# Attention: low halves and the residual sum move from VectorE to GpSimd, the gated output gets two buffers

## The diff under test

GpSimd takes over both subtractions of `lo_parts` and the addition of the residual (`add_gated`); VectorE keeps the multiplication with the gate, which now goes into two buffers in turn. TensorE's waits for the bank `ps_nd` are on the multiplication instead of the addition. In GpSimd's program the addition stands after the first mask of a unit, and the subtractions stand after `rotate` and `rstd_of`, ahead of the other three masks.

```diff
@@ -150,7 +150,7 @@
         recip = sb("recip", [P, QT, HG])
         att = sb("att", [P, 2, QT, D])
         att_t = sb("att_t", [P, KC, P])
-        gated = sb("gated", [P, D])
+        gated = sb("gated", [P, 2, D])
         w_qkv = sb("w_qkv", [P, KC, 3 * D])
         w_o = sb("w_o", [P, KC, D])
         gate_a = sb("gate_a", [P, B, D])
@@ -308,6 +308,22 @@
                 q_v = q_aug[:, par, t, :].rearrange("p (h w) -> p h w", w=HW)
                 nc.gpsimd.memset(q_v[:, :, 3 * DK:3 * DK + 1], 0.0).then_inc(row_cleared, 1)
 
+            def lo_parts(T):
+                par, t = place(T)
+                pool.wait_ge(hi_done, 2 * T + 2)
+                r = rot[:, :].rearrange("p (w h d) -> p w h d", w=2, h=H)
+                q_v = q_aug[:, par, t, :].rearrange("p (h w) -> p h w", w=HW)
+                k_v = k_aug[:, :].rearrange("p (h w) -> p h w", w=HW)
+                nc.gpsimd.tensor_tensor(q_v[:, :, DK:2 * DK], r[:, 0], q_v[:, :, 0:DK], ALU.subtract).then_inc(lo_done, 1)
+                nc.gpsimd.tensor_tensor(k_v[:, :, 2 * DK:3 * DK], r[:, 1], k_v[:, :, 0:DK], ALU.subtract).then_inc(lo_done, 1)
+
+            def add_gated(X):
+                par, t = place(X)
+                if t == 0:
+                    pool.wait_ge(xr_loaded[par], 16 * (X // (2 * QT) + 1))
+                pool.wait_ge(gated_done, X + 1)
+                nc.gpsimd.tensor_tensor(xr[:, par, t, :], xr[:, par, t, :], gated[:, X % 2, :], ALU.add).then_inc(x1_done, 1)
+
             def clear_future(U, kb):
 
                 pool.wait_ge(exp_done, NSHOT * U + EXP_UPTO[kb])
@@ -343,17 +359,24 @@
                 rotate(T)
                 if T + 2 <= LEAD:
                     rstd_of(T + 2)
+                lo_parts(T)
 
             for U in range(NU):
-                T = U + LEAD
+                T, X = U + LEAD, U - QT
                 clear_future(U, 0)
+                if X > 0:
+                    add_gated(X - 1)
                 if T < NT:
                     rotate(T)
                 if T + 1 < NT:
                     rstd_of(T + 1)
+                if T < NT:
+                    lo_parts(T)
                 clear_future(U, 1)
                 clear_future(U, 2)
                 clear_future(U, 3)
+            for X in range(NU - 1 - QT, NT):
+                add_gated(X)
 
         @block.tensor
         def _(pe):
@@ -511,7 +534,7 @@
 
                 pe.wait_ge(u_kept, W + 1)
                 ge(pe, att_done, W)
-                ge(pe, x1_done, W - QT + 1)
+                ge(pe, gated_done, W - QT + 1)
                 for qt in range(QT):
                     last = nc.tensor.transpose(ps_nd[:, qt * P:(qt + 1) * P], u_sb[:, W % 2, qt * P:(qt + 1) * P], ident[:, :])
                 last.then_inc(den_ps, 1)
@@ -519,7 +542,7 @@
             def att_transposes(X, units):
                 par, t = place(X)
                 pe.wait_ge(att_done, units)
-                ge(pe, x1_done, X)
+                ge(pe, gated_done, X)
                 for k in range(KC):
                     last = nc.tensor.transpose(ps_nd[:, k * P:(k + 1) * P], att[:, par, t, k * P:(k + 1) * P], ident[:, :])
                 last.then_inc(att_tp, 1)
@@ -770,15 +793,6 @@
                     nc.vector.tensor_tensor(b2[:, :, :, e], qk2[:, :, :, 1 - e],
                                             s2[:, None, :, e].to_broadcast([P, 2 * H, DK // 2]), ALU.mult).then_inc(rope_done, 1)
 
-            def lo_parts(T):
-                par, t = place(T)
-                dve.wait_ge(hi_done, 2 * T + 2)
-                r = rot[:, :].rearrange("p (w h d) -> p w h d", w=2, h=H)
-                q_v = q_aug[:, par, t, :].rearrange("p (h w) -> p h w", w=HW)
-                k_v = k_aug[:, :].rearrange("p (h w) -> p h w", w=HW)
-                nc.vector.tensor_tensor(q_v[:, :, DK:2 * DK], r[:, 0], q_v[:, :, 0:DK], ALU.subtract).then_inc(lo_done, 1)
-                nc.vector.tensor_tensor(k_v[:, :, 2 * DK:3 * DK], r[:, 1], k_v[:, :, 0:DK], ALU.subtract).then_inc(lo_done, 1)
-
             def keep_qt(T, ps):
                 par, t = place(T)
                 dve.wait_ge(aug_ps, 2 * T + 1)
@@ -811,13 +825,9 @@
                                         ALU.mult).then_inc(att_done, 1)
 
             def residual(X):
-                par, t = place(X)
-                if t == 0:
-                    dve.wait_ge(xr_loaded[par], 16 * (X // (2 * QT) + 1))
                 dve.wait_ge(o_ps, X + 1)
-                nc.vector.tensor_tensor(gated[:, :], ps_nd[:, KC * P:KC * P + D], gate_a[:, X // QT, :], ALU.mult).then_inc(gated_done, 1)
-                dve.wait_ge(gated_done, X + 1)
-                nc.vector.tensor_tensor(xr[:, par, t, :], xr[:, par, t, :], gated[:, :], ALU.add).then_inc(x1_done, 1)
+                ge(dve, x1_done, X - 1)
+                nc.vector.tensor_tensor(gated[:, X % 2, :], ps_nd[:, KC * P:KC * P + D], gate_a[:, X // QT, :], ALU.mult).then_inc(gated_done, 1)
 
             statistics(0)
             dve.wait_ge(ct_ps, 1)
@@ -843,7 +853,6 @@
                     keep_modulation(3, ps_max[:, 0, :], 2)
                 if T == 2:
                     keep_gates()
-                lo_parts(T)
             keep_qt(LEAD - 1, ps_b[:, :])
             modulate(LEAD, ps_nd)
             for s in range(NSHOT):
@@ -864,11 +873,8 @@
                         statistics(T + 1)
                     if s == 3 and U:
                         divide(U - 1)
-                    if s == 4:
-                        if T < NT:
-                            lo_parts(T)
-                        if T + 1 < NT:
-                            normalise(T + 1)
+                    if s == 4 and T + 1 < NT:
+                        normalise(T + 1)
                 if V < NU:
                     negated(V)
                 if T < NT:
```

## The computation

```python
mod = (_silu(L0_c) @ L0_wmod).reshape(8, 6, 1, -1)
sa, ca, ga, sb, cb, gb = (mod[:, i] for i in range(6))   # ga, gb kept at least 0.25 from zero
h = _layernorm(x) * (1 + ca) + sa
Q, K, V = split_heads(h @ Wq.T + bq), split_heads(h @ Wk.T + bk), split_heads(h @ Wv.T + bv)
Q, K = _rope(Q, pos), _rope(K, pos)
weights = softmax(where(causal, Q @ K.T / sqrt(16), NEG_INF))
x = x + ga * (concat(weights @ V) @ Wo.T + bo)
h = _layernorm(x) * (1 + cb) + sb
x = x + gb * ffn(h)              # 8 experts, each token through the one it is routed to
```

## Baseline

| | before |
|---|---|
| median of 3 runs | 1020.08 us (1019.74 to 1022.78) |
| the profiled execution's own time | 1018.22 us |
| its span | 1016.5 us |
| TensorE busy | 803.0 us (79%) |
| VectorE busy | 627.3 us (62%) |
| ScalarE busy | 481.3 us (47%) |
| GpSimd busy | 376.5 us (37%) |

### One profiled run, no edit

One profiled execution on the slowest core, in us unless ns is written; L12 is line 12 of the kernel. 1 busy time (PEld: TensorE's weight loads), 2 busy tenths in 40 slices (PEclk: granted clock), 3 DMA queues, 4 the chain that ended last, 5 costly groups with the idle time before them and its releaser, 6 DMA issues. The chain is left out here.

```text
span 1016.5 us, 21696 instructions
## 1 busy us (share of the span) xinstructions
PE 803.0 (79%) x7678; PEld 513.5 (51%) x7679; DVE 627.3 (62%) x1195; ACT 481.3 (47%) x888; POOL 376.5 (37%) x457
## 2 busy tenths in 40 slices
PE   5858999999999999998873773039868878779786
PEld 3434444444444444444332773027657666667674
DVE  4758888788888878886623887924324433424343
ACT  1326666666666666666630556814323333323232
POOL 4203332233233223322212335643544445444543
PEclk9979999999999999999985655559979989989899
DMA  5100000101002020100005677711222212212210
GB/s 189 64 1 22 2 1 1 63 2 64 1 2 63 1 64 1 43 2 22 22 21 167 217 237 167 229 37 49 63 64 63 59 52 60 60 48 60 65 33 13
DMA packets 46967, 60.74 MB, mean 60 GB/s; under 512 B 10314, under 2 KB 40117, under 8 KB 46744
## 3 DMA queue, kind: packets, MB, share of 16 engines
q1 hardware_dynamic: 39336, 41.61, 13.3%
q0 software_dynamic: 7536, 17.73, 6.3%
HBM read 48.65 MB, written 13.53 MB: 61 GB/s over the span
## 5 line engine op out<-in xcount | busy, mean ns | idle before, releaser
L793 DVE TENSOR_REDUCE row_max<-ps_max 128x2 f32<-128x1024 f32 (+2 forms) x192 | 200.0, 1041 | 57.2 <-PE ps_max L462 54.5
L654 ACT ACTIVATE prob<-ps_sc 128x1024 f32<-128x1024 f32 (+1 forms) x192 | 169.1, 881 | 116.2 <-PE ps_sc L489 113.6
L315 POOL TENSOR_SCALAR_AFFINE_SELECT prob<-prob 128x512 f32<-128x512 f32 x128 | 84.0, 656 | 308.0 <-ACT prob L654 307.8
L1436 PE MATMUL ps_h<-tok_t,w_hi 128*128 128x128 f16 x1248 | 142.6, 231 | 35.3 <-issue 34.1
L1513 DVE CAST hid_hi<-hid 128x512 f16<-128x512 f32 x78 | 34.3, 440 | 159.8 <-ACT hid L1491 152.1
L1436 PE MATMUL ps_h<-tok_t,w_lo 128*128 128x128 f16 x624 | 130.1, 229 | 3.5 <-issue 3.5
L1436 PEld LDWEIGHTS ps_h<-tok_t,w_hi 128*128 x1248 | 94.1, 103 | 48.7 <-issue 36.3
L1483 ACT ACTIVATE tok_t<-ps_x 128x512 f16<-128x512 f16 x40 | 23.9, 597 | 187.4 <-PE ps_x L1421 181.1
L1491 ACT ACTIVATE hid<-ps_h,b_t 128x128 f32<-128x128 f32 x312 | 88.4, 372 | 44.6 <-remote 28.4
L502 PE MATMUL ps_pv<-prob,v_sb 128*32 128x512 f32 (+3 forms) x1024 | 97.3, 453 | 0.0
L1395 POOL DMA_INDIRECT out<-y,token x39 | 39.5, 1013 | 136.4 <-DVE y L1526 135.1
(11 more groups left out here) (229 smaller groups left out, 1521.2 us busy)
## 6 DMA issues: line engine op xcount, KB each, us to landing
raw<-w SPq DMA_DIRECT2D x32, 512.0 KB, 4.6
xs<-x SPq DMA_DIRECT2D x8, 512.0 KB, 4.5
xr<-x SPq DMA_DIRECT2D x8, 512.0 KB, 3.8
x_dram<-xr SPq DMA_DIRECT2D x8, 512.0 KB, 3.6
x<-x_dram SPq DMA_DIRECT2D x8, 512.0 KB, 4.7
h_dram<-rows SPq DMA_DIRECT2D x8, 512.0 KB, 3.3
prob<-wmod SPq DMA_DIRECT2D x1, 1536.0 KB, 8.3
gate_a<-gates_dram SPq DMA_DIRECT2D x1, 1024.0 KB, 5.2
```

Source lines behind the costliest of these rows:

```text
L315: nc.gpsimd.affine_select(out=diag, in_=diag, compare_op=ALU.is_ge, fill=0.0, base=0, pattern=[[0, HG], [1, P]], channel_multiplier=-1).th ...
L654: nc.scalar.activation(p_kb[:, :, first * L:(first + n) * L], ps_sc[:, :, 0:n * L], ACT.Exp, scale=SCALE).then_inc(exp_done, 1)
L793: nc.vector.tensor_reduce(dst, ps_max[:, :, 0:n * L].rearrange("p j (m l) -> p j m l", m=n), AX.X, ALU.max).then_inc(max_done, 1)
L1436: last = mm(o, w[:, bass.ds(e, 1), k, f * P:(f + 1) * P].rearrange("p e f -> p (e f)"), tok_t[:, half, part, k, :], start=(n == 0 and f % ...
```

## Forecast, written ahead of the run

The prediction took TensorE's order of work as the bound: 27 stalls of 2.3 us make 62 us, less about 2 us, so 60 us more and 1080 us, 8 times in 10 between 1062 and 1100 us.

## Timing with the edit

The kernel now needs 8.7% more time.

The changed kernel takes 1108.85 us (1102.37 to 1113.8, 10 runs) against 1020.41 us (1016.24 to 1024.69, 10 runs) of the kernel before timed with it: ratio 1.0865, 95% interval 1.0835 to 1.0895, so 88 us slower.

A forecast was written before the change was run, and what follows sets the result against it.

The forecast's parts named there:

- the stall: In 27 attention-loop units TensorE's weighing waits for the second key block's mask: 2.3 us each, 62 us, nothing given back.
- TensorE and not VectorE bounds the loop: In the attention loop TensorE has work for 95.53 of 100 us against VectorE's 82.60, so TensorE's order is the bound.
- The rival that VectorE paces the loop: VectorE paces the loop through the bank of maxima; 32 x 1.26 us come off, about 980 us; chance of faster 0.06.
- GpSimd must wait for the high halves: Before the second block's mask, GpSimd waits for ScalarE's high halves until 341.98, then makes two subtractions, 0.65 to 0.8 us each.
- 343.4 plus 0.63 less 341.79: Low halves end about 343.4, the mask takes 0.63 us, and TensorE weighed at 341.79 before; claimed stall 2.3 us.
- the granted clock: TensorE's clock may drop a little with an engine that now idles, which would only add time; no size given.
- 1 to 2 us less in the tail: In the tail the bank is released one addition earlier, which was credited with saving 1 to 2 us.

## Review

### Why the direction was right and the size wrong

- Forecast was 1080 us, between 1062 and 1100; measured 1108.85. The direction and the stall held; the size did not, as a second term was missing. The main cause of the measured outcome is that the subtractions stand ahead of the mask of the second block of keys in GpSimd's in-order program, so that TensorE, which weighs that block with V, stands still until both and then the mask are done: with only those two swapped, and all moved work left on GpSimd, the kernel took 1024.97 us, against 1021.33 us of the kernel before timed beside it.
- That TensorE and not VectorE bounds the loop held. With VectorE relieved of 24.5 us in the 27 units that prepare a tile, and the stall gone, those units took 395.31 us against 394.74. The rival that VectorE paces the loop, which would have given 980 us, is out.
- That GpSimd must wait for the high halves, and then needs 1.3 to 1.6 us for two subtractions, held: 0.67 and 0.72 us were measured, after 1.57 us of idle time.
- A stall of 2.3 us in each of 27 units, 62 us in all, of which nothing is given back: nearly. (The forecast's own terms, 343.4 plus 0.63 less 341.79, give 2.24.) TensorE's waits for the mask came to 62.7 us in the changed kernel, 2.3 us each. But with the stall partly filled by products that keep TensorE busy, and the clock at 0.99, the 27 units took only 55.2 us more than before (16.67 us each against 14.62), and the whole kernel 58 us (1079.56 against 1021.33). So about 7 us of the waits were given back within the units.
- The step that failed is the granted clock. The forecast said that it may drop a little and only add, and gave it no term in the sum of 60 us. The clock over the 27 units fell from 0.99 to 0.92, in spells at 1.2 GHz behind about half of the stalls. What TensorE does in a spell takes longer (one projection took 1.66 us instead of 1.13), and as TensorE is the bound, so do the units. Keeping TensorE busy in the stall brought the clock back to 0.99 and the kernel from 1108.85 to 1079.56 us: that term is 29 us, a third of the loss; without it the time lies inside the range. A row of the profile before hinted at it: at the end of the attention loop, from 450 to 530 us, with TensorE busy 66.05 of 80 us, the clock (third number from the end) was 0.94, where it was 1.00 at 95.53 of 100.

```profile
450.00:530.00 80.00, 66.05 (x650) 30.03 (x648) 45.94 (x73) 46.10 (x67) 16.69 (x26) 0.94 0.07 21
```

- Of 1 to 2 us less in the tail, as the bank is released one addition earlier, nothing can be told in the time: with the residual part of the change alone (the residual sum on GpSimd, the gated output in two buffers) the kernel took 1019.46 us against 1021.33, a ratio of 0.9983 (0.9961 to 1.0004). In its trace TensorE's three waits for that bank behind the loop do shrink, from 3.3 to 1.8 us.

Open: with the low halves behind the mask the kernel is still 0.35% slower than before (0.14 to 0.56), while the 27 units are only 0.6 us longer in its trace. The profiled execution reaches the first unit 3.5 us later, at a lower clock in the stretch ahead of it (0.74 against 0.86), but the kernel with the residual part alone reaches it 2.4 us later at the same 0.74, and that kernel is not slower than before. Where these last 3 to 4 us come from was not settled.

### What to carry to other kernels

Before an operation moves to an engine with idle time, look where it lands in that engine's order: what it waits for becomes a wait of all that stands behind it, and here a GpSimd that had been 37% busy held up TensorE. Put work that waits late behind work that is ready early, as long as its own reader comes later still. And price a stall of a TensorE that bounds the loop twice: once for the wait, and once for a clock that may fall because of it; here these were 55 and 29 us.

### What the runs showed of the hardware that was not expected

A wait of 2.3 us in units of 17.7 us, both means over the 27 units, was enough to lower the granted clock from 0.99 to 0.92 over the loop, though TensorE was still busy 399.25 of 478.77 us. Fourteen products of no use, 1.69 us in each stall, made the whole program 29 us faster. Moving the low halves to GpSimd did not slow VectorE's reductions of the maxima: their mean over the whole execution was 1044 ns after and 1041 ns before, and one that overlapped a low half on GpSimd took 1.23 us, as the same one did before.
